# First layer's main product on the array's quadrants, and a new order with two residuals per pair summed in PSUM in the second block

### Which function is being tuned?

```python
# block 0: all 32 images are needed, for mean and var
A1 = einsum('noi,bint->bont', P1, A)            # per column n a 32x32 matrix over rows
A3 = einsum('noi,bin->bon', P3, A.mean(-1))
x = relu(A1 + 0.1 * A3[..., None])
xn = (x - mean(x, (0, 2, 3))) * rsqrt(var(x, (0, 2, 3)) + eps);  return xn * gamma + beta

# block 1: dense(x, W, b) = silu(x @ W + b), mlp2 is two of them, residual(x) = x + mlp2(x)
self_message, kemb_0, kemb_1 = mlp2(kemb, ...), mlp2(kemb, ...), mlp2(kemb, ...)
m = einsum('bikh,bkjh->bijh', kemb_0, kemb_1)
m = residual(residual(m, mult_W[0]), mult_W[1])
return residual(self_message * m, out_W)

x = x + block0(gn(x)); x = x + block1(gn(x)); x = x + block2(gn(x)); x = x + block3(gn(x))
```

### What does the change do?

- `layer0` works on quadrants: for each pair of columns four matmuls of 64 rows by 64 columns of the array, with weights P1 of [64, 64], in place of two of 128x128. Even and odd columns land in different halves of the partitions, so the core's own chunk is loaded a second time in that layout (`XOWN`), and the copy of P1 and P3 in SBUF are half as large and loaded apart.
- The constant rows CTC are added by TensorE in PSUM (four small matmuls), so the row factors are copied by ScalarE and no longer added by VectorE. Relu and its squares take the whole chunk in one instruction, except in the last chunk. The order on all three engines changes.
- In the second block `m1a` is `m @ W` plus `mlp @ W`, two sets of matmuls into the same PSUM banks, in place of one after an addition on VectorE; `oa` is treated in the same way. The message product is cut into four parts, with other products between them. VectorE's statistics and line sums are reordered, and some filler matmuls change (`BUSY`, `WARM`).

```diff
-JOBS = (("xt", 0, 0), ("xt", 1, 1), ("c1", 0, 2), ("k1", 0, 3), ("l1", 0, 0), ("c1", 1, 2), ("k2", 0, 1), ("l2", 0, 3),
-        ("k1", 1, 0), ("l1", 1, 2), ("ein", 0, 1), ("k2", 1, 3), ("m0a", 0, 0), ("s1", 0, 2), ("m0b", 0, 1), ("l2", 1, 3),
-        ("s2", 0, 0), ("m1a", 0, 2), ("m1b", 0, 3), ("s1", 1, 1), ("ein", 1, 0), ("oa", 0, 2), ("m0a", 1, 1), ("ob", 0, 3),
-        ("m0b", 1, 2), ("s2", 1, 0), ("m1a", 1, 1), ("c2", 0, 3), ("m1b", 1, 2), ("yu", 0, 0), ("yl", 0, None), ("oa", 1, 1), 
-        ("t", 0, 3), ("ob", 1, 2), ("yt", 0, None), ("c2", 1, 1), ("yu", 1, 3), ("t", 1, 2), ("yl1", 1, None), ("c3", 0, 1),
-        ("yl2", 1, None), ("yt", 1, None), ("l3", 0, None), ("c3", 1, 1), ("l3q", 0, None))
-
-SIDE = {1: ("s1", 1)}
-
-BUSY = {(0, 0): (1, 3), (1, 1): (4, 7)}
-
-WARM = 8
+JOBS = (("xt", 0, 0), ("xt", 1, 1), ("c1", 0, 2), ("k1", 0, 3), ("l1", 0, 0), ("c1", 1, 2), ("k2", 0, 1), ("l2", 0, 0),
+        ("k1", 1, 3), ("l1", 1, 1), ("k2", 1, 2), ("l2", 1, 0), ("ein", 0, 3), ("s1", 0, 1), ("ein1", 0, None),
+        ("s1", 1, 2), ("ein2", 0, None), ("s2", 0, 0), ("ein3", 0, None), ("ein", 1, 1), ("m0a", 0, 0), ("ein1", 1, None),
+        ("s2", 1, 2), ("m0b", 0, 3), ("ein2", 1, None), ("m1p", 0, None), ("m1a", 0, 0), ("ein3", 1, None), ("m1b", 0, 3),
+        ("m0a", 1, 2), ("op", 0, None), ("m0b", 1, 1), ("oa", 0, 0), ("m1p", 1, None), ("m1a", 1, 2), ("ob", 0, 3),
+        ("m1b", 1, 1), ("op", 1, None), ("oa", 1, 2), ("c2", 0, 3), ("ob", 1, 1), ("yu", 0, 0), ("yl", 0, None),
+        ("c2", 1, 2), ("yu", 1, 1), ("t", 0, 3), ("yt", 0, None), ("yl", 1, None), ("t", 1, 2), ("yt", 1, None),
+        ("c3", 0, 3), ("l3", 0, None), ("c3", 1, 3), ("l3q", 0, None))
+
+BUSY = {(0, 0): (1, 3), (1, 0): (0, 3), (1, 1): (2, 3)}
+
+WARM = 12
...
-        P13 = sb("P13", [P, 2, WB, P])
+        P1 = sb("P1", [P, WB, 2 * H])
+        P3 = sb("P3", [P, WB, 2 * H])
+        XOWN = sb("XOWN", [P, CHUNK])
...
-            def relu(ch, u):
-                n = 2 * ch + u
-                act.wait_ge(sem("relu_mm"), n + 1)
+            def relu(ch):
+                act.wait_ge(sem("relu_mm"), ch + 1)
                 if ch > 0:
-                    act.wait_ge(sem("relu_sq"), n - 1)
-                nc.scalar.activation(R[:, 1024 * u:1024 * (u + 1)], unit(2 + u), ACT.Relu,
-                                     accum_out=xs[:, 0, n:n + 1]).then_inc(sem("relu_done"), 1)
-
-            def relu_squares(ch, u):
-                n = 2 * ch + u
-                if n < 2 * NCH - 1:
-                    act.wait_ge(sem("relu_done"), n + 1)
-                else:
-                    act.wait_ge(sem("last_relu"), 1)
-                if n > 0:
-                    act.wait_ge(sem("relu_sq"), n)
-                nc.scalar.activation(JUNK[:, :], R[:, 1024 * u:1024 * (u + 1)], ACT.Square,
+                    act.wait_ge(sem("relu_sq"), ch)
+                nc.scalar.activation(R[:, :], ps[:, 4:8, :].rearrange("p a n -> p (a n)"), ACT.Relu,
+                                     accum_out=xs[:, 0, ch:ch + 1]).then_inc(sem("relu_done"), 1)
+
+            def last_relu():
+                act.wait_ge(sem("relu_mm"), NCH)
+                act.wait_ge(sem("relu_sq"), NCH - 1)
+                nc.scalar.activation(R[:, 0:1024], unit(2), ACT.Relu,
+                                     accum_out=xs[:, 0, NCH - 1:NCH]).then_inc(sem("relu_done"), 1)
+
+            def last_squares(u):
+                act.wait_ge(*((sem("last_relu"), 1) if u else (sem("relu_done"), NCH)))
+                act.wait_ge(sem("relu_sq"), NCH - 1 + u)
+                n = NCH - 1 + u
+                nc.scalar.activation(JUNK[:, 0:1024], R[:, 1024 * u:1024 * (u + 1)], ACT.Square,
                                      accum_out=xs[:, 1, n:n + 1]).then_inc(sem("relu_sq"), 1)
 
+            def copy_rows(ch):
+                act.wait_ge(sem("ct_mm"), ch + 1)
+                if ch >= 2:
+                    act.wait_ge(sem("relu_mm"), ch - 1)
+                nc.scalar.activation(CTB[:, ch % 2, :], ps[:, 2 + (ch + 1) % 2, 256:512], ACT.Copy
+                                     ).then_inc(sem("ctb_ready"), 1)
+
+            def relu_squares(ch):
+                act.wait_ge(sem("relu_done"), ch + 1)
+                if ch > 0:
+                    act.wait_ge(sem("relu_sq"), ch)
+                nc.scalar.activation(JUNK[:, :], R[:, :], ACT.Square, accum_out=xs[:, 1, ch:ch + 1]).then_inc(sem("relu_sq"), 1)
+
...
+            for ch in range(1, NCH - 1):
+                copy_rows(ch)
+                if ch + 2 < NCH:
                     mean_squares(ch + 2)
-                if ch > 0:
-                    relu_squares(ch - 1, 0)
-                if 0 < ch < NCH - 2:
+                if ch + 3 < NCH:
+                    squares(ch + 3)
+                relu(ch)
+                if ch + 2 < NCH:
                     deviations(ch + 2)
-                if 0 < ch < NCH - 3:
-                    squares(ch + 3)
-                if ch > 0:
-                    relu_squares(ch - 1, 1)
-                relu(ch, 0)
-                if ch < NCH - 1:
-                    relu(ch, 1)
-
-            relu_squares(NCH - 1, 0)
-            relu_squares(NCH - 1, 1)
+                relu_squares(ch)
+            copy_rows(NCH - 1)
+            last_relu()
+            last_squares(0)
+            last_squares(1)
...
-            def factors0(ch):
-                dve.wait_ge(sem("ct_mm"), ch + 1)
-                if ch == 0:
-                    dve.wait_ge(sem("ctc_ready"), 1)
-                if ch >= 2:
-                    dve.wait_ge(sem("relu_mm"), 2 * (ch - 1))
-                TT(CTB[:, ch % 2, :], ps[:, 2 + (ch + 1) % 2, 256:512], CTC[:, :], ALU.add).then_inc(sem("ctb_ready"), 1)
-
-
-            dve.wait_ge(sem("x_loaded0"), 16)
+            dve.wait_ge(*loaded(0))
             TT(SQ[:, 0, CHUNK // 2:CHUNK], X[:, 0, CHUNK // 2:CHUNK], X[:, 0, CHUNK // 2:CHUNK], ALU.mult
                ).then_inc(sem("first_squared"), 1)
             pairs(0)
             variances(0)
             clamp(0)
-            pairs(1)
             scaled_rows(0)
             means(0)
+            mean_sums(0)
+            pairs(1)
+            column_sums(0)
+            normalised_sums(0)
+            dve.wait_ge(sem("b1_loaded"), 16)
+            both_channels(0)
             variances(1)
             clamp(1)
-            dve.wait_ge(sem("b1_loaded"), 16)
-            for ch in range(NCH + 1):
-
-                filling = ch == 1
-                if ch > 0:
-                    if ch + 1 < NCH and not filling:
-                        pairs(ch + 1)
-                    if ch == 2:
-                        factors0(ch - 1)
-                    if ch < NCH:
-                        scaled_rows(ch)
-                    if ch != 2:
-                        factors0(ch - 1)
-                    if ch < NCH:
-                        means(ch)
-                    if filling:
-                        both_channels(ch - 1)
-                        pairs(ch + 1)
-                        mean_sums(ch)
-                        column_sums(ch)
-                    if ch + 1 < NCH:
-                        variances(ch + 1)
-                        clamp(ch + 1)
-                    if not filling:
-                        both_channels(ch - 1)
-                if ch < NCH:
-                    if not filling:
-                        mean_sums(ch)
-                        column_sums(ch)
-                    normalised_sums(ch)
+            for ch in range(1, NCH):
+                if ch + 1 < NCH:
+                    pairs(ch + 1)
+                scaled_rows(ch)
+                means(ch)
+                if ch + 1 < NCH:
+                    variances(ch + 1)
+                    clamp(ch + 1)
+                mean_sums(ch)
+                column_sums(ch)
+                normalised_sums(ch)
+                both_channels(ch)
...
-            def residual(job, s, done):
-                dve.wait_ge(*out_of(job, s))
-                TT(M(s), M(s), HT(s), ALU.add).then_inc(sem(done), 1)
-
-            def times_self(s):
+            def first_sum(s):
+
+                dve.wait_ge(*out_of("m0b", s))
+                dve.wait_ge(*out_of("ein", s))
+                link(TT(K0T(s), M(s), HK(s), ALU.add))
                 dve.wait_ge(*out_of("s2", s))
-                dve.wait_ge(sem("res1"), s + 1)
-                TT(M(s), M(s), SELF(s), ALU.mult).then_inc(sem("z1_ready"), 1)
-
-            def add_m(s):
-
-                dve.wait_ge(sem("z1_ready"), s + 1)
-                TT(XBS[:, s, :], XBS[:, s, :], M(s), ALU.add).then_inc(sem("m_added"), 1)
+                TT(K0T(s), K0T(s), SELF(s), ALU.mult).then_inc(sem("m0_scaled"), 1)
+
+            def add_first(s):
+                dve.wait_ge(sem("m0_scaled"), s + 1)
+                TT(XBS[:, s, :], XBS[:, s, :], K0T(s), ALU.add).then_inc(sem("m_added"), 1)
+
+            def second_scaled(s):
+                dve.wait_ge(*out_of("m1b", s))
```

(245 more changed lines are left out.)

62 lines of the change are left out of this document (30 added, 32 removed).

### What did one profiled run look like?

One profiled execution on the slowest core, in us unless ns is written; L12 is line 12 of the kernel. 1 busy time (PEld: TensorE's weight loads), 2 busy tenths in 40 slices (PEclk: granted clock), 3 DMA queues, 4 the chain that ended last, 5 costly groups with the idle time before them and its releaser, 6 DMA issues.

```text
span 256.0 us, 5693 instructions; the slowest of 8 cores (250.0 to 256.0 us)
## 1 busy us (share of the span) xinstructions
PE 209.8 (82%) x2174; PEld 131.6 (51%) x2174; DVE 158.4 (62%) x271; ACT 134.5 (53%) x210; POOL 29.7 (12%) x26
## 2 busy tenths in 40 slices
PE   5587989999988256778596699798789999959992
PEld 5236566666766153252251235543369999934330
DVE  1239798888994566613535882976792356994233
ACT  2427087668766783808518303022589999211343
POOL 0040220271000000000000000000900000010023
PEclk9997999999999959989859779999999999988999
DMA  6995423930000000000009930000002960000013
GB/s 173 288 330 215 165 63 114 336 133 0 4 0 4 0 0 0 0 5 0 3 5 287 376 160 0 0 0 0 0 5 54 348 262 3 0 0 0 3 41 124
DMA packets 3338, 22.39 MB, mean 87 GB/s; under 512 B 496, under 2 KB 752, under 8 KB 1520
## 3 DMA queue, kind: packets, MB, share of 16 engines
q1 hardware_dynamic: 3312, 22.03, 24.8%
HBM read 20.98 MB, written 1.05 MB: 86 GB/s over the span
## 4 chain that ended last, share of the span: by engine, by line
PE 58%; DVE 16%; issue 10%; ACT 9%; DMA 3%; POOL 1%; DVEq 1%; ACTq 0%; POOLq 0%
PE ps L988 58%; ACT WORK L446 4%; DMA WORK<-xall 3%; DVE WORK L767 2%; DVE CSUM L631 1%; ACT R L390 1%; DVE WORK L601 1%; DVE st L741 1%; DVE sums L806 1%; ACT R L441 1%; POOL gm L329 1%; DVE XBS L799 1%; ACT JUNK L401 1%; DVE WORK L895 1%; ACT XBS L452 1%
## 5 line engine op out<-in xcount | busy, mean ns | idle before, releaser
L988 PE MATMUL ps<-WORK,WT 64*64 64x512 f32 (+1 forms) x224 | 42.9, 664 | 9.8 <-DVE WORK L767 3.7
L446 ACT ACTIVATE WORK<-ps,BC 128x1024 f32<-128x1024 f32 x24 | 25.9, 1112 | 34.4 <-PE ps L988 34.4
L988 PE MATMUL ps<-BANDS 128*64 128x128 f32 x576 | 34.7, 279 | 1.4 <-ACT BANDS L507 1.2
L988 PEld LDWEIGHTS ps<-BANDS 128*64 128x64 f32 x576 | 33.6, 178 | 3.1 <-issue 2.8
L988 PE MATMUL ps<-WORK,P 128*128 128x256 f32 x128 | 31.2, 399 | 3.0 <-ACT R L390 1.6
L988 PEld LDWEIGHTS ps<-WORK,P 128*128 128x128 f32 x128 | 24.8, 199 | 9.2 <-issue 5.8
L988 PEld LDWEIGHTS ps<-WORK,WT 64*64 64x64 f32 (+1 forms) x224 | 12.7, 153 | 31.4 <-issue 30.9
L390 ACT ACTIVATE R<-ps 128x1024 f32<-128x1024 f32 x15 | 15.2, 1020 | 12.3 <-PE ps L988 12.3
L988 PE MATMUL ps<-WORK,SHARE 128*32 128x256 f32 x256 | 19.0, 444 | 2.0 <-DMA WORK<-xall 2.0
L522 ACT ACTIVATE BANDS<-ps 64x512 f32<-64x512 f32 x32 | 19.2, 600 | 0.3
L601 DVE TENSOR_TENSOR WORK<-WORK,R 128x2048 f32<-128x2048 f32 x8 | 18.3, 2283 | 0.0
(11 more groups left out here) (143 smaller groups left out, 292.4 us busy)
## 6 DMA issues: line engine op xcount, KB each, us to landing
WORK<-xall SPq DMA_DIRECT2D x8, 1024.0 KB, 6.4
BANDS<-band SPq DMA_DIRECT2D x1, 3072.0 KB, 17.7
BANDS<-band SPq DMA_DIRECT2D x1, 2560.0 KB, 10.8
BANDS<-band SPq DMA_DIRECT2D x1, 2048.0 KB, 9.6
BANDS<-band SPq DMA_DIRECT2D x1, 1536.0 KB, 8.9
WT<-wmats SPq DMA_DIRECT2D x1, 1344.0 KB, 10.0
P<-p SPq DMA_DIRECT2D x1, 1024.0 KB, 12.8
out<-WORK SPq DMA_DIRECT2D x4, 256.0 KB, 2.1
```

Source lines behind the costliest of these rows:

```text
L446: nc.scalar.activation(dst, unit(unit_of(job, s)), ACT.Silu, bias=BC[:, bias:bias + 1]).then_inc(out_of(job, s)[0], 1)
L988: return nc.tensor.matmul(o, lhsT, rhs, start=start, stop=stop)
```

### How long did it take before?

| what | value |
|---|---|
| median of 3 runs | 258.34 us (257.65 to 259.77) |
| the profiled execution | 257.55 us, span of the slowest core 256.0 us |
| spans of the eight cores | 250.0 to 256.0 us |
| TensorE, VectorE, ScalarE busy | 82%, 62%, 53% of the span |
| chain that ended last | 58% PE, 16% DVE, 10% issue, 9% ACT |
| chunk main products, `ps<-WORK,P` (x128) | 31.2 us busy |
| one dense product of the second block (8 matmul instructions) | 1.09 us |
| one activation of [128, 1024] after it | 1.11 us |
| first layer's statistics ready | 87.8 us |
| contexts of the second pair (start of the last part) | 181.8 us |

### What did the forecast say?

TensorE set the first layer's pace, and VectorE would after the change; the second block's pairs ran badly staggered. 258.3 - 8.5 (first layer) - 7.5 (second block) = 242.3 us; predicted 242, 8 times in 10 between 235 and 250.

### Did it help?

Slower: a run takes 3.1% more time than it did.

The changed kernel takes 265.25 us (median of 4 runs, 264.92 to 266.63) against 258.0 us for the kernel before: the ratio is 1.031, with an interval of 1.026 to 1.036. It is slower, by about 7 us, where 16 us less were forecast. The profiled execution took 265.53 us, with a span of 264.0 us on the slowest core.

What follows compares the result with a forecast made beforehand.

Steps and rivals of the forecast that it cites:

- The main product's own time: First layer, TensorE: 128x128 matmuls with mostly zero blocks take 3.69 us; on four quadrants side by side, 1.9.
- The pace of a steady chunk: First layer: 8.03 us a chunk becomes 7.1 to 7.4, limited by VectorE; 0.8 us counted on each of five chunks.
- The start: First layer: VectorE ends some 4 to 5 us earlier, also because its first scaling no longer waits for the second chunk.
- The tail of the first layer: From VectorE's sums of the last chunk to the layer's statistics: about 6.5 us in place of 10.3.
- The second block: Pair 1's turned message product to its last sum takes 25.3 us against a bare chain of about 17; 7.5 us less.
- The way to the other side: First layer's coupled full-width relu, squares and main product keep 8.5 us a chunk; about 262 us; slower by over 1%: 0.03.

### Why was the prediction wrong?

The forecast was 242 us, 16 less; the kernel took 265.25, 7 more.

**The main cause of the measured outcome: TensorE ran at half clock where the change had left it too little to do.** With filler products of ones in four of TensorE's idle places, and the order of all real work as in the changed kernel, it took 258.03 us, ratio 0.993 to the kernel before, in place of 1.031. On one core the last two main products of the first layer went from 2.94 and 3.69 us back to 1.96, and the third block's first contexts (products of 128x512) from 6.25 to 3.67; the granted clock of the stretch from 76 to 84 us went from 0.71 back to 1.00. Without this loss the changed kernel is level with the one before; with it, it is 3% slower. The forecast took every duration at full clock and had no such term. It is some 7 of the 23 us between forecast and result; the other 16 are below. The Trainium skill, "TensorE: Matmul & The Clock Gate", section "HAM oscillation — how this bites in real kernels", tells of a kernel whose matmuls start slow again after each wait for a DMA. This case's trace agrees that matmuls behind repeated waits ran slow, with a clock of 0.71 where the main products had come to wait 2.29 us each, here for relu.

**The main product's own time: right.** Put at 1.9 us from 3.69, it measured 1.96 at full clock. By the Trainium skill, "TensorE: Matmul & The Clock Gate", section "Packing small matmuls — row/col tiling", small matmuls on different tiles of the array run at the same time. The trace agrees: 16 quadrant products took 1.96 us where 8 of full size took 3.69.

**The pace of a steady chunk: right in size, wrong in what sets it.** Forecast 7.1 to 7.4 us by VectorE; it was 7.35. It is a closed chain through the one PSUM buffer: main product 1.96, constant rows 0.63, row factors 0.65, a copy 0.38, added rows 1.15, relu 1.88 and its accumulator 0.19, with the hand-overs between them; then the next main product may begin. With relu by halves (and fillers) the same chunk took 6.9 us. Before the change relu went by halves, so the chain was shorter beside its longer main product.

**The start: the step that failed by most.** The forecast had VectorE end 4 to 5 us earlier, also because its first scaling no longer waits for the second chunk. By medians over the cores that scaling came at 14.7 us, where it had come at 14.8; VectorE's sums for the second chunk came 9.0 us later (37.4 for 28.4), and those for the last chunk 7.6 us later. The new lists had put three waits ahead of the second chunk's sums: 4.0 to 5.2 us on the eight cores for TensorE's sums of the second chunk, which stood behind the first main product; 2.3 to 3.2 us for the sums of the third chunk; 2.1 to 2.8 us for the third chunk's variances, behind a relu and a square of 1.9 us each on ScalarE. Fillers alone brought 1.7 us of this back. With fillers and the first chunks' order put back nearly as it was, these sums came at 31.5 us, 4.2 earlier than with fillers alone, and 2.3 of the 4.2 were left at the statistics; the kernel then took 253.45 us, ratio 0.984. A first try at this order without fillers, which put relu of the first chunk ahead of the third chunk's factors on ScalarE, gained 6.2 us at the start, had 0.8 left five chunks later and took 263.68 us.

**The tail of the first layer: failed too.** Forecast: with the main product cheap, VectorE's last sums would be followed by the statistics after 6.5 us in place of 10.3. It was 11.0 us (median of the cores), and 9.5 with the fillers. The last chunk's main product could not be done ahead: it waited for the whole relu of the chunk before, and so began after VectorE's last sums (83.94 against 83.47 us on one core). The last chunks take 7.35 us at full clock; before the change the last two took 6.2 and 6.5.

Together: 8.5 us less were forecast for the first layer, and it took 8.2 more. It started 9.0 us late, made up 3.6 over five chunks, lost 2.1 at the last chunk and 0.7 in the tail. Even with fillers and the repaired start its statistics came at 85.0 us, against 84.3 before the change, so no run of the new first layer had any of the gain that was forecast for it.

**The second block: right, but not at the end of the kernel.** Forecast 7.5 us less; the second pair's last sum gained 10.6 us against the statistics, and came 12.1 us earlier with this half of the change alone. But the third block then gave back 9.0 us, and the forecast had kept nothing for that (it had VectorE do the raw sums later, at no price). Part of it is the clock and part the order: fillers took 1.5 to 2.1 us off, three moved places in the lists 2.8 to 3.5, in which the clock has its share (the first figure is from the table's medians, the second core by core). For the rest the traces suggest that the pairs are less staggered: the first pair's last sum came 20.0 us ahead of the second's before, so its third block ran while the second pair was still in the second; it is 10.2 us now (slowest cores). That is argued from the traces; no run was made for it. This half alone, on the old first layer, is still a gain: 254.49 us, ratio 0.982.

**The way to the other side** named in the forecast, a coupled chain of relu, squares and product with late column sums and 262 us in all, pointed at the right place, but gave the chain a pace of 8.5 us, which was 7.35, and a chance of 3% to a kernel slower by over 1%. What it missed is that the chain leaves TensorE idle, and what that costs in clock.

### What carries over to other kernels?

Work taken off TensorE in a stage where another engine or a chain then sets the pace is not only no gain: the idle time can halve the clock of what comes next. Before counting such a saving, look for the places where TensorE will wait again and again (2.29 us here), and price the matmuls behind them at both levels; groups of 7 to 12 filler products were a cheap test here. When an order changes, go through the first turn of every in-order list and ask of each entry what it waits for and what stands behind it: here three such waits made the second chunk 9 us late. When a whole-tile instruction replaces two halves, follow the buffer once around its loop, and check the last turn by itself, since it has none of the overlap that the steady turns have; and when one half of a pair of streams is sped up to meet the other, ask what ran in the gap.

### What did the runs show of the hardware?

- The granted clock fell from 1.00 to 0.71 (parts of a window at 1.2 GHz, parts at 2.4) in a stretch in which TensorE was never idle for more than 2.3 us at a time and was busy for 4.88 to 5.53 us of 8. In the same stretch before the change, on the slowest core, it was busy for 7.25 and 6.97 us, and stayed at 1.00.
- Filler matmuls in the same waits, 2.05 us per group of 16 instructions, kept it at 1.00; the main product behind such a group began at the same point of its chunk, 7.35 us after the one before.
- With relu by halves TensorE paused inside the fifth chunk's main product on six of eight cores, always after 25 of its 32 instructions, for 0.2 to 1.7 us of idle time. It went on 0.8 to 1.5 us after a 16 KB transfer of the "instruction" queue had ended, which suggests a wait for instructions; no run tests it. From 15 us to the first statistics no such idle time of TensorE is over 0.23 us on any core of the other kernels.
